# Scores of group 1 turned: keys stationary, block transposes on VectorE

### What does this kernel compute?

```python
h = ada_rms(x, time_emb, ln1_w, ln1_tw)
q, k, v = h @ Wq.T, h @ Wk.T, h @ Wv.T          # q: 8 heads, k and v: one head
q, k = apply_rope(q), apply_rope(k)
scores = einsum('bkgsd,bktd->bkgst', qg, k) / sqrt(HD)
ctx = einsum('bkgst,bktd->bkgsd', softmax(scores), v)
x = x + ctx @ Wo.T
h = ada_rms(x, time_emb, ln2_w, ln2_tw)
out = x + (silu(h @ Wg.T) * (h @ Wu.T)) @ Wd.T
```

### Which lines change?

Group 1 takes the form of groups 2 and 3: keys stationary, a block transpose of the scores and one of the probabilities on VectorE. TensorE's transposes and ScalarE's copy of group 1 are gone. VectorE's split of the down weights of chunks 4 and 5, which stood behind chunk 3, now stands behind chunk 4's gating, and the transpose of the probabilities behind chunk 3.

```diff
@@ -336,7 +336,7 @@
                     pe.wait_ge(x2_ready, CT * g)
                     pe.wait_ge(h2_lo, CT * g)
                 pe.wait_ge(kbd_ready, done(g, c0, n))
-                if g > 1:
+                if g:
 
                     for c in range(CT):
                         mm = pe.matmul(ps_s[:, span(c, 1, HG * P)], kbd[:, c].rearrange("p b t -> p (b t)"),
@@ -351,12 +351,7 @@
 
             def turn_probs(g, c, n):
                 pe.wait_ge(prob_ready, done(g, c, n))
-                if g:
-                    pe.wait_ge(h2_lo, CT * g)
-                else:
-                    pe.wait_ge(in_pb, 16)
-                if g == 1:
-                    pe.wait_ge(vbd_ready, CT * (g + 1))
+                pe.wait_ge(in_pb, 16)
                 for i in range(n * HG):
                     mm = pe.transpose(bank_t(g, c, n)[:, span(i, 1, P)], prob[:, span(c * HG + i, 1, P)], ident)
                 mm.then_inc(probT_ps, n)
@@ -462,8 +457,6 @@
                 scores(a, 0, CT)
                 for m in range(2, 5):
                     gate_up(g, m)
-                if a == 1:
-                    turn_probs(a, 0, CT)
                 gate_up(g, 5)
                 context(a, 0, CT)
                 gate_up(g, 6)
@@ -646,7 +639,7 @@
                 return ap.rearrange("p (n t) -> p n t", t=SEQ)
 
             def rows_of(g, c, n):
-                return by_row(score[:, :] if g > 1 else bank_s(g, c, n))
+                return by_row(score[:, :] if g else bank_s(g, c, n))
 
             def turn_scores(g):
 
@@ -661,8 +654,8 @@
                 dve.transpose(probT[:, :], prob[:, :]).then_inc(probT_ready, CT)
 
             def take_max(g, c, n):
-                if g > 1:
-                    dve.wait_ge(turned_ready, CT * (g - 1))
+                if g:
+                    dve.wait_ge(turned_ready, CT * g)
                 else:
                     dve.wait_ge(scores_ready, done(g, c, n))
                 dve.tensor_reduce(top[:, span(c, n, HG * BPT)], rows_of(g, c, n), AX.X, ALU.max).then_inc(top_ready, n)
@@ -800,8 +793,7 @@
                     hidden(g, 0)
                 gated(g, 1)
                 hidden(g, 1)
-                if a > 1:
-                    turn_scores(a)
+                turn_scores(a)
                 take_max(a, 0, CT)
                 take_below(a, 0, CT)
                 gated(g, 2)
@@ -811,12 +803,11 @@
                         finish(g - 1, c)
                 gated(g, 3)
                 hidden(g, 3)
+                turn_prob(a)
+                gated(g, 4)
+                hidden(g, 4)
                 if g == 0:
                     low_down()
-                else:
-                    turn_prob(a)
-                gated(g, 4)
-                hidden(g, 4)
                 gated(g, 5)
                 hidden(g, 5)
                 invert(a, 0, CT)
@@ -923,10 +914,8 @@
 
             def exps(g, c, n):
                 act.wait_ge(below_ready, done(g, c, n))
-                if g == GROUPS - 1:
+                if g:
                     act.wait_ge(probT_ready, CT * g)
-                elif g:
-                    act.wait_ge(probT_ps, CT * g)
                 sl = span(c, n, HG * P)
                 act.activation(prob[:, sl], below[:, sl], ACT.Exp, scale=float(HD) ** -0.5).then_inc(prob_ready, n)
 
@@ -1012,8 +1001,6 @@
                 if b < GROUPS:
                     squares_1(b)
                 tanh(g, 4)
-                if a == 1:
-                    copy_probT(a, 0, CT)
                 high_hidden(g, 3)
                 tanh(g, 5)
                 high_hidden(g, 4)
```

### What does the profiler show before the change?

One profiled execution on the slowest core, in us unless ns is written; L12 is line 12 of the kernel. 1 busy time (PEld: TensorE's weight loads), 2 busy tenths in 40 slices (PEclk: granted clock), 3 DMA queues, 4 the chain that ended last, 5 costly groups with the idle time before them and its releaser, 6 DMA issues.

```text
span 107.1 us, 2359 instructions
## 1 busy us (share of the span) xinstructions
PE 102.3 (96%) x761; PEld 95.4 (89%) x761; DVE 72.7 (68%) x175; ACT 53.1 (50%) x141; POOL 51.8 (48%) x73
## 2 busy tenths in 40 slices
PE   5999789999999999999999999999999999999990
PEld 3876578769999999999999999999999999999990
DVE  1379779895876993698999837899954446556311
ACT  3155859997886246225762452346425524444300
POOL 1027494999999885205257351052523400555500
PEclk9999999999999999999999999999999999999999
DMA  2979999700000000000020000000200000200011
GB/s 61 280 196 317 422 418 421 294 18 0 0 3 0 6 0 0 0 0 6 0 101 0 0 0 9 0 0 0 98 6 0 0 0 0 101 6 0 0 49 49
DMA packets 3419, 7.66 MB, mean 72 GB/s; under 512 B 592, under 2 KB 1616, under 8 KB 3408
## 3 DMA queue, kind: packets, MB, share of 16 engines
q1 hardware_dynamic: 3120, 7.25, 18.4%
q10 hardware_dynamic: 288, 0.27, 1.1%
HBM read 6.47 MB, written 1.05 MB: 70 GB/s over the span
## 4 chain that ended last, share of the span: by engine, by line
PE 88%; DVE 7%; issue 2%; ACT 1%; DVEq 0%
PE ps_gu L412 43%; PE ps_a L375 4%; PE ps_a L283 4%; PE ps_a L285 4%; PE ps_d L283 4%; PE ps_d L284 4%; PE ps_a L284 4%; PE ps_d L285 4%; PE ps_s L385 3%; PE ps_d L292 3%; PE ps_t L385 2%; PE ps_s L342 2%; PE ps_t L301 2%; PE ps_s L348 2%; PE ps_t L394 1%
## 5 line engine op out<-in xcount | busy, mean ns | idle before, releaser
L1066 POOL TENSOR_TENSOR hf_l<-hf,hf_h 128x256 fp32r<-128x256 f32 x32 | 25.2, 790 | 38.7 <-ACT hf_h L951 38.7
L412 PE MATMUL ps_gu<-h_h,wgu_h 128*128 128x256 f32 x128 | 27.1, 293 | 0.0
L412 PE MATMUL ps_gu<-h_l,wgu_h 128*128 128x256 f32 x128 | 25.6, 282 | 0.0
L412 PE MATMUL ps_gu<-h_h,wgu_l 128*128 128x256 f32 x128 | 25.6, 281 | 0.0
L944 ACT ACTIVATE th<-ps_gu 128x256 f32<-128x256 f32 x32 | 12.2, 382 | 22.0 <-PE ps_gu L412 21.7
L412 PEld LDWEIGHTS ps_gu<-h_h,wgu_h 128*128 128x128 f32 x128 | 20.0, 189 | 0.8 <-ACT h_h L922 0.6
L728 DVE SCALAR_TENSOR_TENSOR sg<-th,ps_gu 128x256 f32<-128x256 f32 x32 | 13.3, 416 | 10.8 <-ACT th L944 10.6
L412 PEld LDWEIGHTS ps_gu<-h_h,wgu_l 128*128 128x128 f32 x128 | 19.7, 188 | 0.0
L412 PEld LDWEIGHTS ps_gu<-h_l,wgu_h 128*128 128x128 f32 x128 | 19.6, 188 | 0.0
L951 ACT ACTIVATE hf_h<-hf 128x256 fp32r<-128x256 f32 x32 | 13.2, 412 | 9.5 <-DVE hf L737 9.5
L737 DVE TENSOR_TENSOR hf<-sg,ps_gu 128x256 f32<-128x256 f32 x32 | 13.4, 419 | 0.9
(11 more groups left out here) (151 smaller groups left out, 184.5 us busy)
## 6 DMA issues: line engine op xcount, KB each, us to landing
wgu<-in_w_gu SPq DMA_DIRECT2D x4, 512.0 KB, 9.4
xk<-in_x_tok SPq DMA_DIRECT2D x2, 512.0 KB, 10.2
wd<-in_w_d SPq DMA_DIRECT2D x2, 512.0 KB, 10.8
out_x<-xk SPq DMA_DIRECT2D x3, 256.0 KB, 2.2
pb<-in_pack_b SPq DMA_DIRECT2D x1, 576.0 KB, 7.3
xt<-in_xT SPq DMA_DIRECT2D x1, 512.0 KB, 8.1
wqkv<-in_w_qkv SPq DMA_DIRECT2D x1, 320.0 KB, 4.8
pa<-in_pack_a SPq DMA_DIRECT2D x1, 288.0 KB, 3.0
```

What stands on the lines that cost most here:

```text
L412: mm = pe.matmul(ps_gu[:, n % RING, part, :], w[:, m, span(part * KH + k, 1, P)], h[:, k, :], start=(step == 0 and k == 0), stop=(step == ...
L1066: pool.tensor_tensor(hf_l[:, m], hf[:, m], hf_h[:, m].bitcast(F32), ALU.subtract).then_inc(hf_lo, 1)
```

### How fast was the old version?

| what | value |
|---|---|
| median of 3 runs | 108.79 us (108.61 to 109.77) |
| profiled execution, and its span | 108.88 us, 107.1 us |
| busy TensorE, VectorE, ScalarE, GpSimd | 102.3, 72.7, 53.1, 51.8 us |
| the same from 22 to 62 us of the span | 39.95, 31.88, 22.42, 26.49 us |
| granted TensorE clock | 1.00 |
| chain: scores of group 1 (L348), of group 2 (L342) | 0.89 us, 0.86 us |

### What happened to the run time?

New time over old: 1.0227, so slower.

The changed kernel took 111.79 us (median of 6 runs), the kernel before 108.94 us (6 runs): ratio 1.0227, 95% interval 1.0166 to 1.0289, so 2.3% slower. The profiled execution took 111.63 us, its span is 109.8 us, and the granted TensorE clock is 1.00 as before.

The account below looks back on a forecast made before the run. TensorE was taken to set the pace, busy 39.95 of 40.00 us; its 0.47 us gain is given back at the projection, and the scaled tile's turn begins 0.1 to 0.3 us later: 108.9 us, between 108.3 and 109.4 us.

Parts of the forecast that it names:

- TensorE is relieved of 0.47 us at most: TensorE, 22 to 62 us: four transposes of group 1's probabilities gone, 0.44 us, and scores 0.03 us cheaper.
- VectorE takes over 1.4 us: VectorE, ahead of the context's normalisation: one transpose of scores and one of probabilities, 0.70 us each.
- the forecast 0.7 us: Group 1's exponentials start 0.7 us later; ScalarE's tanh of chunks 3 and 4 behind them slips 0.3 to 0.4 us.
- the turned context is ready 0.3 to 0.5 us later: Before the projection: turned context ready at 36.9 to 37.1 us, not 36.56 us; TensorE would ask at 36.6 us.
- VectorE's idle time would not all be filled: VectorE's idle times of 0.57, 0.18 and 0.65 us could hold just 1.4 us, but will not all be filled.
- gives TensorE's 0.47 us back: At the projection: TensorE, early by 0.47 us at most, loses that again because the turned context is late.
- the delay would run on unchanged to the turn of the scaled tile: Residual sum, squares and scaling: the same 0.3 to 0.5 us delay runs through, with no slack behind it.
- forecast 0.1 to 0.3 us later: TensorE's turn of the scaled tile, at 42.34 us before, begins 0.1 to 0.3 us later; the end changes by that.
- The way to the other side: VectorE's idle times absorb both transposes, the residual sum is early enough, all 0.47 us kept: 108.3 us; faster by over 1% 0.04.
- Moving VectorE's split of chunks 4 and 5 back by a chunk: VectorE, ahead of the context's normalisation: the low parts of the down weights stay in the same stretch; no cost given.

### Why was the prediction wrong?

The prediction was 108.9 us, no change within 1%; the kernel took 111.79 us, 2.3% more than the 108.94 us of the kernel before.

The main cause: the subtraction of the row maxima of group 1, which had read the scores from PSUM (the memory that TensorE writes its sums to), now reads two tensors in SBUF (the on-chip memory that GpSimd works in too), and it was held by a 2.39 us GpSimd instruction that reads SBUF (the low parts of the down weights of chunks 0 to 3). It took 2.23 us and not 0.69 us, 1.54 us. With nothing else altered in the changed kernel but the turned scores put in a PSUM bank, it took 0.69 us under the same GpSimd instruction, the kernel took 110.16 us (1.0034 times the kernel before, 0.9987 to 1.0081), and the stage from group 0's first gating matmul to group 1's, 21.84 us before and 24.10 us after the change, took 22.58 us. That is 1.52 of the 2.26 us lost in the stage; a second hold of the same kind, below, makes the rest. The Trainium skill, "SBUF — State Buffer", section "Who interferes with whom", has the rule: a VectorE instruction with two SBUF inputs contends with a GpSimd instruction that reads SBUF, and one with at most one SBUF input, outside the two-port modes, does not. The traces agree on both halves: 2.23 against 0.69 us for the subtraction, and 0.69 us for the maximum of the same SBUF scores under the same GpSimd instruction.

Point by point:

- That TensorE is relieved of 0.47 us at most came close. With the scores in PSUM and the splits of the down weights of chunks 4 to 7 left out, GpSimd's and VectorE's, the stage took 21.33 us, 0.51 us less than before.
- That VectorE takes over 1.4 us, two transposes of 0.70 us, was where the prediction failed. The transposes took 0.71 and 0.70 us, but what moved to VectorE was priced by them alone. That the subtraction's operand moved from PSUM to SBUF was not looked at, nor what GpSimd does at that moment. The step cost 1.4 us of transposes and 1.54 us of hold, and the exponentials began 2.35 us later in the stage than before, not the forecast 0.7 us (0.82 us with the scores in PSUM).
- That the turned context is ready 0.3 to 0.5 us later was right for VectorE's queue by itself: counted from the start of the stage, it was ready 13.28 us in before, and 13.62 us in with the scores in PSUM, 0.34 us later. In the changed kernel it was 15.14 us, 1.86 us later. That VectorE's idle time would not all be filled was right too: of the 1.40 us, 0.50 us were still idle with the scores in PSUM, in front of two gatings that waited for their tanh.
- That the projection, by waiting for the turned context, gives TensorE's 0.47 us back held with both holds gone: it waited 0.5 us, and the stage took 21.85 us, against 21.84 us before.
- That the delay would run on unchanged to the turn of the scaled tile missed a second hold. The two rotation products of the next group, two SBUF inputs each, slid into GpSimd's 1.48 us split of the down weights of chunks 6 and 7 and took 2.00 us and not 1.32 us. With the scores in PSUM and that split left out as well they took 0.93 us and the stage 21.85 us. So the start of the scaled tile's turn on TensorE, forecast 0.1 to 0.3 us later, came out as 2.23 us later in the changed kernel, 0.71 us with the first hold gone, and 0.00 us with both gone. In the last case the products took 0.39 us less than before, so no run shows this step with the products as they were.
- The way to the other side, 108.3 us with all of TensorE's relief kept, needed idle time on VectorE that it could not use: the relief showed only when 0.83 us of its own splitting was left out as well.
- Moving VectorE's split of chunks 4 and 5 back by a chunk cost nothing: alone in the kernel before, the stage took 21.83 us, and the kernel 1.001 times the time of before (0.9964 to 1.0056). In the changed kernel, though, these 0.83 us lie on the chain.

Why 1.54 us of hold on an engine that is not the bottleneck reach the end: VectorE had 1.40 us of idle time in this stretch, of which the two transposes, 1.40 us themselves, could fill only 0.90 us, so nothing was left to take up a hold. In the changed kernel the sixth chunk's gating, the projection and the seventh chunk's down product waited 1.1, 0.6 and 0.6 us.

### What carries over to other kernels?

Price a moved instruction by where its operands lie, not by its shape: here a subtraction with two SBUF inputs lasted 2.23 us, nearly what was left of the GpSimd instruction beside it (1.69 us) plus its own 0.69 us, while with one input in PSUM it took 0.69 us under the same GpSimd instruction. When work goes to VectorE, read GpSimd's timeline at the same microseconds; long GpSimd instructions (2.39 us here) are the ones to keep clear of, and results that VectorE reads again can stay in a free PSUM bank. Cutting the 2.39 us instruction into four shortened the hold of the subtraction from 1.54 to 0.59 us, but moved some of it elsewhere: the stage came down by 0.73 us only, and the kernel took 111.59 us. Before giving an engine off the critical path more work, add up its idle time in that very stage, and ask how much of it the order of instructions lets it use: here 0.90 of 1.40 us, for 1.40 us of new work.

### What did the hardware show beyond that?

The hold goes both ways. GpSimd's reciprocal root of 128x2 (L1029) took 1.15 us in the changed kernel's span, against 0.70 us in the same place before, beside VectorE's split of the down weights, two SBUF inputs, which ran from 35.38 to 36.21 us:

```profile
35.63 1.15 POOL L1029 TENSOR_TENSOR rstd<-ms,half_neg 128x2 f32<-128x2 f32 x1
```

With that split left out it took 0.70 us. And with GpSimd's split of the down weights cut into four instructions of 0.74 us, VectorE's subtraction was held for 0.59 us (1.28 - 0.69) and the next of GpSimd's four for 0.45 us (1.19 - 0.74). In these cases the instruction that came second took its own time plus what was left of the first, less 0.15 us: 0.69 + 1.69 - 0.15 = 2.23 us for the subtraction in the changed kernel, 0.69 + 0.74 - 0.15 = 1.28 us for it beside the four, 0.74 + 0.59 - 0.15 = 1.18 us for the third of the four, which took 1.19 us, and 0.70 + 0.58 - 0.15 = 1.13 us for the reciprocal root, which took 1.15 us. So the one that comes first is not interrupted; what the two share is not seen in the traces.

A block transpose of 128x512 in float32 took the same time from PSUM to PSUM (0.72 us), from PSUM to SBUF (0.71 us) and within SBUF (0.70 us).
